# A transformer layer on one core: the second weight group in six transfers, and a new order of the first ten units

## The chip, the cores and the metric

The kernel runs on one core of a Trainium2 chip. Five engines work side by side, each through its own instruction queue in order, and wait for each other only at semaphores: TensorE (PE, matrix products into PSUM), VectorE (DVE), ScalarE (ACT), GpSimd (POOL) and SyncE (SP), whose queue issues the DMA transfers. The metric is the time of one execution in microseconds (us) on the device.

## The reference, cut to what matters

For four sequences of 256 tokens and 256 channels, with `f` (the side input) and `cond` (64 numbers per sequence), the layer computes

```python
def cond_ref(r, f, w, u, time_emb):          # two-sided linear recurrence over tokens
    tf = sigmoid(sum(time_emb))
    decay = exp(-exp(w)) * (0.5 + 0.5 * tf)
    ek, ekv = exp(f), exp(f) * f
    num = forward_scan(ekv) + backward_scan(ekv) - ekv + exp(u + f) * f
    den = forward_scan(ek) + backward_scan(ek) - ek + exp(u + f)
    return sigmoid(r) * num / max(den, 1e-8) * (0.8 + 0.2 * tf)

y = cond_ref(x, f, cond_w, cond_u, cond)
k, q, v = (einsum('ihd,bpd->biph', W, y) for W in (W_K, W_Q, W_V))   # 16 heads of 128
attn = softmax(causal(k q) / sqrt(128))
x = x + W_O @ concat(attn v)
y2 = cond_ref(x, f, cond2_w, cond2_u, cond)
gates = softmax over the top 2 of 8 of (y2 @ gate_w)
out = x + sum_e gates[e] * (y2 @ expert_w[e] + expert_b[e])
```

All inputs and outputs are float32.

## The kernel before

**Tiling.** Attention goes in 16 blocks, each a group of four heads for one sequence; `BLOCKS` begins (group 0, sequence 0), (1, 0), (0, 1), (1, 1). A block has four units, one head each, so units 0 to 3 are group 0 of sequence 0, units 4 to 7 group 1 of the same sequence, and unit 8 is the first that needs sequence 1. Every float32 product is made of three products of a high and a low part: ScalarE copies a value to its high part, VectorE or GpSimd subtracts to get the low part.

**One unit u.** TensorE: `project_qk(u)` (q and k into `psQK`), `scores(u)`, `turn(u)` (transposes the probabilities into `psT`), `values(u)` (into `psZ`); per block two value projections `project_v(i, t)` into `psV` and two halves `output(i, c)` into `psO`. ScalarE: `qk_high`, `exps` (exponentials), `shares` (division by the sum; of the second half only for units 0 to 3, GpSimd has the others), `pT_high`, `z_high`, `v_high`. VectorE: `maxima` (mask and row maximum, lines 882 to 886), `reciprocals` (line 891), `qk_low` (895), `v_low` (899), `pT_low` (904), `z_low` (909). GpSimd: `shares` (433) and `z_last` (439), an addition that finishes the low part of z. A first half of the output needs `z_last` of all four units of its block.

**Weights.** The buffer `raw` holds one group's four matrices as they come from HBM. For each part (a head of q and k, or half of v or o) ScalarE's `refill` copies the high part (line 519) and GpSimd's `refill` subtracts (398). Only then may SP load the next group's part into `raw`: `load_qk(1)` waits until all four q/k parts of group 0 are subtracted, `load_v(1)` until both v parts are. Group 1 is needed from unit 4 on.

**Conditions.** There are eight computations of y, two kinds for four sequences. Number 0 is done before everything else. Number n = 1 is y of sequence 1, n = 2 that of sequence 2. VectorE makes forward scans of the denominator (`xd`) and numerator (`xn`, lines 774), backward scans (`gd`, `gn`, 777), `den` (848), two long reciprocals (`r0`, `r1`, 854) and `y` (860). ScalarE scales in between (`sxd`, `sxn`), makes `e1` and copies y's high part (`yhi`, 600); GpSimd makes `ekv`, a clamp (412), `den` (417), `eukv` (421), `num` (426) and `y_low` (445).

**Order.** The loop over units is written out for each engine: within unit u there are places "M" (middle), "V" (VectorE's, after the reciprocal) and "E" (end), at which the tables `COND_..._AT`, `REFILL_ACT` and `REFILL_POOL` put pieces of the conditions and refills. TensorE's order is written out by hand and is the same in both kernels.

Of the kernel before, what the change touches and what calls it, by code (L numbers as in the profile page):

```python
# [83 lines left out]
    ("qk", 1, 0, 0, "E"),  # L84
    ("qk", 1, 1, 0, "E"),
    ("v", 1, 0, 1, "M"),
    ("qk", 1, 2, 1, "E"),
    ("v", 1, 1, 1, "M"),
    ("qk", 1, 3, 3, "E"),
# [28 lines left out]
    ("o", 0, 0, 2, "E"),  # L118
    ("o", 0, 1, 6, "E"),
    ("qk", 1, 0, 0, "M"),  # L120
    ("qk", 1, 1, 0, "M"),
    ("v", 1, 0, 0, "M"),
    ("qk", 1, 2, 3, "M"),
    ("v", 1, 1, 3, "M"),
    ("qk", 1, 3, 3, "E"),
# [41 lines left out]
def build(nc, ctx, ap):  # L167
# [92 lines left out]
    raw_v, raw_qk, raw_o = sem("raw_v"), sem("raw_qk"), sem("raw_o")  # L260
    consts, const_step, ones_set, tsummed = sem("consts"), sem("const_step"), sem("ones_set"), sem("tsummed")
# [64 lines left out]
    def _(sp):  # L326
# [31 lines left out]
        load_qk(1)  # L358
        load_v(1)
        load_f(2, 4, in_f23)  # L360
        load_o(1)
        load_x(2, 4, in_x23)
# [18 lines left out]
    def _(pool):  # L381
# [68 lines left out]

        work = {}
# [303 lines left out]
    def _(dve):  # L755
# [264 lines left out]
        for u in range(UNITS):  # L1020
# [414 lines left out]
def lay_out(inputs):  # L1435
# [17 lines left out]
    for k, slot in enumerate(EXPERT_SLOTS):  # L1453
        weights[GROUPS, :, slot] = we[k].reshape(P, CB, GH * DH)
# [28 lines left out]
```

## Time and profile before

| | |
|---|---|
| median of 3 runs | 358.46 us (358.39 to 358.51) |
| the profiled execution | 358.29 us, of which the span from first to last instruction is 356.5 us |
| TensorE, weight loads beside it | 338.7 us busy (95%), 314.8 us (88%) |
| VectorE, ScalarE, GpSimd | 308.5 (87%), 251.7 (71%), 223.9 (63%) |
| granted TensorE clock | 1.0 over the whole span |
| idle time of TensorE from 30 to 50 us | 4.26 us |

The busy shares are averages over the span. TensorE's is 95%, and its idle time lies at the start and up to 47 us. A matmul of 256 columns has a recorded duration of about 0.28 us, but in a row of them one starts every 0.12 us. On the other engines a row's duration and the start of the next overlap by about 0.1 us.

### The profile page before, as it was taken

The numbers are of one execution on the slowest core, as the hardware profiler recorded it, in microseconds if no ns is written. First come the engines' busy times: TensorE is split into PE (matmuls) and PEld (weight loads), VectorE is DVE, ScalarE is ACT, GpSimd is POOL, SyncE is SP. The second block draws the span as 40 slices with busy tenths as digits, with TensorE's granted clock in tenths as the row PEclk, the third lists the DMA queues.
The fourth block names the chain that finished last, engine by engine and source line by source line (L and its number), as shares of the span: only waits on it lengthen the run. The fifth ranks groups of instructions, "written<-read, shape, count | busy, mean of one in ns | idle before, by whom it ended". The sixth has DMA issues, their size and how long they took to land.

```text
span 356.5 us, 7425 instructions
## 1 busy us (share of the span) xinstructions
PE 338.7 (95%) x2396; PEld 314.8 (88%) x2396; DVE 308.5 (87%) x888; ACT 251.7 (71%) x685; POOL 223.9 (63%) x237
## 2 busy tenths in 40 slices
PE   0888799999999999999999999999999999999996
PEld 0777689999999999999999999999999989888885
DVE  4988998999999999999998998898756796879865
ACT  5879887989788969887968887888757856321000
POOL 5968887855946597878957996685863635211000
PEclk9999999999999999999999999999999999999999
DMA  4570008100000000013100022100000000000000
GB/s 152 201 235 5 0 2 297 60 4 2 2 0 3 1 2 2 1 61 119 47 13 3 2 60 120 60 2 0 3 0 3 2 0 3 0 0 31 30 31 29
DMA packets 4549, 14.14 MB, mean 40 GB/s; under 512 B 776, under 2 KB 1824, under 8 KB 3872
## 3 DMA queue, kind: packets, MB, share of 16 engines
q1 hardware_dynamic: 4368, 13.67, 11.4%
q8 instruction: 20, 0.33, 0.4%
q14 instruction: 17, 0.14, 0.1%
q10 hardware_dynamic: 144, 0.01, 0.0%
HBM read 12.61 MB, written 1.05 MB: 38 GB/s over the span
## 4 chain that ended last, share of the span: by engine, by line
PE 85%; DVE 7%; ACT 4%; issue 1%; DMA 1%; POOL 0%; DVEq 0%; POOLq 0%
PE psQK L1093 10%; PE psQK L1095 10%; PE psQK L1094 9%; PE psT L1163 6%; PE psO L1093 5%; PE psS L1093 5%; PE psO L1094 4%; PE psO L1095 4%; PE psV L1093 4%; PE psZ L1179 4%; PE psV L1094 4%; PE psV L1095 4%; PE psS L1095 4%; PE psS L1094 4%; PE psS L1148 2%; PE psZ L1181 2%
## 5 line engine op out<-in xcount | busy, mean ns | idle before, releaser
L433 POOL TENSOR_SCALAR prob<-prob,rsum 128x256 f32<-128x256 f32 x60 | 60.0, 999 | 45.0 <-DVE rsum L891 44.7
L658 ACT ACTIVATE prob<-prob,ntop 128x256 f32<-128x256 f32 (+1 forms) x128 | 57.2, 449 | 33.1 <-DVE ntop L883 32.8
L1093 PE MATMUL psQK<-y_hi,w_hi 128*128 128x256 f32 x256 | 73.0, 285 | 1.9 <-DVE y_lo L813 1.0
L1095 PE MATMUL psQK<-y_hi,w_lo 128*128 128x256 f32 x256 | 72.3, 282 | 0.0
L1094 PE MATMUL psQK<-y_lo,w_hi 128*128 128x256 f32 x256 | 72.2, 282 | 0.0
L439 POOL TENSOR_TENSOR z_lo<-z_lo,z_two 128x256 fp32r<-128x256 f32 x64 | 49.0, 766 | 25.9 <-DVE z_lo L909 25.7
L398 POOL TENSOR_TENSOR w_lo<-raw,w_hi 128x512 fp32r<-128x512 f32 x40 | 52.3, 1324 | 6.0 <-ACT w_hi L519 5.9
L1093 PEld LDWEIGHTS psQK<-y_hi,w_hi 128*128 128x128 f32 x256 | 48.7, 190 | 3.9 <-POOL w_lo L398 2.0
L1094 PEld LDWEIGHTS psQK<-y_lo,w_hi 128*128 128x128 f32 x256 | 48.8, 191 | 1.2
L895 DVE TENSOR_TENSOR qk<-psQK,qk 128x512 fp32r<-128x512 f32 x64 | 43.6, 682 | 6.7 <-ACT qk L646 6.2
L1095 PEld LDWEIGHTS psQK<-y_hi,w_lo 128*128 128x128 f32 x256 | 48.8, 191 | 0.0
L646 ACT ACTIVATE qk<-psQK 128x512 fp32r<-128x512 f32 x64 | 37.5, 586 | 6.4 <-PE psQK L1095 6.0
L680 ACT ACTIVATE z_two<-psZ 128x512 fp32r<-128x512 f32 x64 | 37.8, 591 | 4.3 <-PE psZ L1182 4.3
L904 DVE TENSOR_TENSOR pT<-psT,pT 128x384 fp32r<-128x384 f32 x64 | 35.4, 553 | 4.9 <-ACT pT L673 4.7
L1093 PE MATMUL psO<-z_two,w_hi 128*128 128x256 f32 x128 | 37.6, 294 | 0.0
L1095 PE MATMUL psO<-z_two,w_lo 128*128 128x256 f32 x128 | 36.2, 283 | 0.0
L1094 PE MATMUL psO<-z_lo,w_hi 128*128 128x256 f32 x128 | 36.2, 282 | 0.0
L673 ACT ACTIVATE pT<-psT 128x384 fp32r<-128x384 f32 x64 | 30.8, 482 | 5.3 <-PE psT L1163 5.1
L1163 PE MATMUL psT<-identf,prob 128*128 128x128 f32 x192 | 32.2, 276 | 2.4 <-DVE pT L904 2.0
L665 ACT ACTIVATE prob<-prob,rsum 128x128 f32<-128x128 f32 x64 | 25.4, 397 | 4.1 <-DVE rsum L891 4.1
L1093 PE MATMUL psV<-w_hi,y_hi 128*128 128x512 f32 (+1 forms) x66 | 26.2, 398 | 0.6 <-DVE v_lo L899 0.5
L909 DVE TENSOR_TENSOR z_lo<-psZ,z_two 128x256 fp32r<-128x256 f32 x64 | 26.5, 414 | 0.2 <-ACT z_two L680 0.2
(172 smaller groups left out, 1040.0 us busy)
## 6 DMA issues: line engine op xcount, KB each, us to landing
raw<-in_weights SPq DMA_DIRECT2D x5, 1024.0 KB, 6.5
raw<-in_weights SPq DMA_DIRECT2D x10, 512.0 KB, 4.3
out<-fT SPq DMA_DIRECT2D x8, 128.0 KB, 1.7
fT<-in_fT SPq DMA_DIRECT2D x2, 256.0 KB, 5.4
xT<-in_xT SPq DMA_DIRECT2D x2, 256.0 KB, 6.6
fT<-in_fT SPq DMA_DIRECT2D x1, 512.0 KB, 5.4
xT<-in_xT SPq DMA_DIRECT2D x1, 512.0 KB, 5.2
expert_b<-in_expert_b SPq DMA_DIRECT2D x2, 8.0 KB
```

Of the source, the lines that this page charges most:

```text
L398: pool.tensor_tensor(w_view(w_lo[:, g % 2], kind, part), w_view(raw, kind, part), w_view(w_hi[:, g % 2], kind, part).bitcast(F32), ALU.sub ...
L433: pool.tensor_scalar(prob[:, k, P:3 * P], prob[:, k, P:3 * P], rsum[:, k, 1:2], None, ALU.mult).then_inc(shared, 1)
L439: pool.tensor_tensor(z_lo[:, i % 2, h], z_lo[:, i % 2, h].bitcast(F32), z_two[:, i % 2, h, 1].bitcast(F32), ALU.add).then_inc(z_ready, 1)
L646: act.activation(qk_hi[:, u % 2], psQK[u % 2][:], ACT.Copy).then_inc(qk_hi_done, 1)
L658: ins = act.activation(prob[:, k, lo:hi], prob[:, k, lo:hi], ACT.Exp, scale=-1.0, bias=ntop[:, k, q:q + 1], accum_out=ssum[:, k, q:q + 1])
L680: act.activation(z_two[:, i % 2, h], halves(psZ), ACT.Copy).then_inc(z_hi_done, 1)
L895: dve.tensor_tensor(qk_lo[:, u % 2], psQK[u % 2][:], qk_hi[:, u % 2].bitcast(F32), ALU.subtract).then_inc(qk_ready, 1)
L904: dve.tensor_tensor(pT[:, k, 1], psT[:, 0:3 * P], pT[:, k, 0].bitcast(F32), ALU.subtract).then_inc(pT_ready, 1)
L1093: pe.matmul(out, ah, bh, start=first and k == 0, stop=False)
L1094: pe.matmul(out, ah, bl, start=False, stop=False)
L1095: ins = pe.matmul(out, al, bh, start=False, stop=last and k == n - 1)
L1163: ins = pe.transpose(psT[:, n * P:(n + 1) * P], prob[:, u % 2, c * P:(c + 1) * P], identf[:])
```

## The change

The weights array is laid out so that q and k of one head are one contiguous run of 2 KB per partition. Group 1 comes in four transfers, one for each head of q and k, and two for the halves of v; each waits only for the subtraction of the same part of group 0, and has a semaphore of its own. The load of x for the last two sequences moves ahead of that of `o` of group 1.

ScalarE copies group 1's first head before the first `qk_high`, and the other three right after `qk_high(1)`; `o` of group 0 is copied in units 4 and 5 and not before unit 0. On GpSimd the subtractions move likewise, and a wait for VectorE's second numerator scan of condition 1 stands before the first of them. ScalarE and VectorE take the turned probabilities of units 0, 1 and 2 one unit earlier (at the end of, or inside, units 1, 2 and 3). `y`, `yhi` and `y_low` of condition 1 move from the middle of unit 5 to the end of unit 4.

```diff
-    1: (("xd", 0, "M"), ("xn", 0, "E"), ("gd", 1, "M"), ("gn", 2, "V"), ("den", 3, "M"), ("r0", 3, "V"), ("r1", 4, "M"), ("y", 5, "M")),
+    1: (("xd", 0, "M"), ("xn", 0, "E"), ("gd", 1, "M"), ("gn", 2, "V"), ("den", 3, "M"), ("r0", 3, "V"), ("r1", 4, "M"), ("y", 4, "E")),
...
 REFILL_ACT = (
-    ("qk", 1, 0, 0, "E"),
-    ("qk", 1, 1, 0, "E"),
...
+    ("v", 1, 0, 0, "E"),
     ("v", 1, 1, 1, "M"),
+    ("o", 0, 0, 4, "E"),
+    ("o", 0, 1, 5, "E"),
...
+        if kind == "qk" and t is raw:
+            return raw_by_head[:, part]
...
-        load_qk(1)
-        load_v(1)
+        for h in range(GH):
+            sp.wait_ge(wlo_qk, h + 1)
+            sp.dma_start(raw_by_head[:, h], ap["weights"][1, :, SLOT_Q:SLOT_K + 1].rearrange("p s c n -> p (s c n)").rearrange(
+                "p (h n) -> p h n", h=GH)[:, h].rearrange("p (s c n) -> p s c n", s=2, c=CB)).then_inc(raw_qk_second[h], 16)
+        for c in range(CB):
+            sp.wait_ge(wlo_v, c + 1)
+            sp.dma_start(raw[:, SLOT_V, c], ap["weights"][1, :, SLOT_V, c]).then_inc(raw_v_second[c], 16)
         load_f(2, 4, in_f23)
+        load_x(2, 4, in_x23)
         load_o(1)
-        load_x(2, 4, in_x23)
...
+        def after_scans():
+            pool.wait_ge(c_dve[1], 5)
...
+        at(0, "M", after_scans)
...
         first_y_high(1)
-        for part in range(2):
-            refill("o", 0, part)
+        refill("qk", 1, 0)
         qk_high(0)
         qk_high(1)
+        for h in range(1, GH):
+            refill("qk", 1, h)
         do(-1, "E")
         for u in range(UNITS):
...
-            if u >= 2:
+            if u > 4:
                 pT_high(u - 2)
             exps(u)
+            if u == 1:
+                pT_high(0)
...
             if u + 2 < UNITS:
                 qk_high(u + 2)
+            if u == 3:
+                pT_high(2)
...
             if u < TT:
                 v_high(0, u)
+            if u == 2:
+                pT_high(1)
             do(u, "E")
...
-            if u >= 2:
+            if u == 3 or u > 4:
                 pT_low(u - 2)
             do(u, "M")
+            if u == 1:
+                pT_low(0)
             reciprocals(u)
...
                 qk_low(u + 2)
+            if u == 3:
+                pT_low(2)
```

GpSimd after condition 1's first clamp, up to `y_low`. Before (398 subtracts weights, 417 `den`, 421 `eukv`, 426 `num`, 408 `ekv` of condition 2, 439 `z_last`, 445 `y_low`):

```order
L398 TENSOR_TENSOR w_lo<-raw,w_hi 128x4x128 x2
L398 TENSOR_TENSOR w_lo<-raw,w_hi 128x512
L417 TENSOR_TENSOR tiles<-tiles 128x512
L421 TENSOR_TENSOR tiles<-tiles,fT 128x512
L426 TENSOR_TENSOR tiles<-tiles 128x512
L398 TENSOR_TENSOR w_lo<-raw,w_hi 128x512
L398 TENSOR_TENSOR w_lo<-raw,w_hi 128x4x128
L398 TENSOR_TENSOR w_lo<-raw,w_hi 128x512
L408 TENSOR_TENSOR tiles<-tiles,fT 128x512
L398 TENSOR_TENSOR w_lo<-raw,w_hi 128x4x128
L439 TENSOR_TENSOR z_lo<-z_lo,z_two 128x256
L433 TENSOR_SCALAR prob<-prob,rsum 128x256
```

The same stretch after (408 now subtracts, 427 `den`, 431 `eukv`, 436 `num`, 418 `ekv`, 449 `z_last`, 455 `y_low`):

```order
L408 TENSOR_TENSOR w_lo<-raw,w_hi 128x4x128 x2
L427 TENSOR_TENSOR tiles<-tiles 128x512
L408 TENSOR_TENSOR w_lo<-raw,w_hi 128x4x128
L431 TENSOR_TENSOR tiles<-tiles,fT 128x512
L436 TENSOR_TENSOR tiles<-tiles 128x512
L408 TENSOR_TENSOR w_lo<-raw,w_hi 128x4x128
L408 TENSOR_TENSOR w_lo<-raw,w_hi 128x512 x2
L418 TENSOR_TENSOR tiles<-tiles,fT 128x512
L449 TENSOR_TENSOR z_lo<-z_lo,z_two 128x256
L443 TENSOR_SCALAR prob<-prob,rsum 128x256
L455 TENSOR_TENSOR y_lo<-tiles,y_hi 128x512
L449 TENSOR_TENSOR z_lo<-z_lo,z_two 128x256
```

`eukv` is now the third operation from `den` on, with a head's subtraction between them, and the two subtractions of v follow `num`. `y_low` stands directly ahead of `z_last` of unit 1; before it came after it. The two subtractions of `o` of group 0 stand later, on either side of the shares of unit 6.

ScalarE from the end of unit 4 into unit 5. Before (680 `z_high`, 665 `shares`, 673 `pT_high` of unit 3, 658 `exps(5)`, 652 `v_high`, 600 `yhi`):

```order
L680 ACTIVATE z_two<-psZ 128x512
L665 ACTIVATE prob<-prob,rsum 128x128
L673 ACTIVATE pT<-psT 128x384
L658 ACTIVATE prob,ssum<-prob,ntop 128x256
L658 ACTIVATE prob,ssum<-prob,ntop 128x128
L652 ACTIVATE v_hi<-psV 128x512
L600 ACTIVATE y_hi<-tiles 128x512
```

After (619 `yhi`, 538 the refill of `o`, 692 `pT_high` of unit 3):

```order
L699 ACTIVATE z_two<-psZ 128x512
L684 ACTIVATE prob<-prob,rsum 128x128
L619 ACTIVATE y_hi<-tiles 128x512
L538 ACTIVATE w_hi<-raw 128x512
L692 ACTIVATE pT<-psT 128x384
L677 ACTIVATE prob,ssum<-prob,ntop 128x256
L677 ACTIVATE prob,ssum<-prob,ntop 128x128
```

`yhi` and a refill of `o` now stand ahead of the turned probabilities of unit 3; before, `yhi` stood behind the exponentials of unit 5.

VectorE in the same place. Before (909 `z_low(1)`, 882 and 883 the maxima of unit 5, 904 `pT_low(3)`, 860 `y`, 774 the forward scans `xd` of condition 2):

```order
L909 TENSOR_TENSOR z_lo<-psZ,z_two 128x256
L882 TENSOR_TENSOR first_mask<-psS,negmask 128x128
L883 ISA prob,ntop<-psS,negmask 128x256
L883 ISA ntop 128x1
L886 ISA prob,ntop<-psS,first_mask 128x128
L886 ISA ntop 128x1
L904 TENSOR_TENSOR pT<-psT,pT 128x384
L860 SCALAR_TENSOR_TENSOR tiles<-tiles,tout,psO 128x512
L774 SCALAR_TENSOR_TENSOR tiles<-decay,tiles 128x256 x2
```

After (935 `z_low(1)`, 886 `y`, 908 to 912 the maxima, 930 `pT_low(3)`, 800 the scans):

```order
L935 TENSOR_TENSOR z_lo<-psZ,z_two 128x256
L886 SCALAR_TENSOR_TENSOR tiles<-tiles,tout,psO 128x512
L908 TENSOR_TENSOR first_mask<-psS,negmask 128x128
L909 ISA prob,ntop<-psS,negmask 128x256
L909 ISA ntop 128x1
L912 ISA prob,ntop<-psS,first_mask 128x128
L912 ISA ntop 128x1
L930 TENSOR_TENSOR pT<-psT,pT 128x384
L800 SCALAR_TENSOR_TENSOR tiles<-decay,tiles 128x256 x2
```

`y` now stands ahead of the maxima of unit 5; the forward scans follow `pT_low(3)` directly.

## Rows read from the trace of the kernel before

**Rows 1.** The profile's page, part 4: shares of the chain that ended last, by engine.

```profile
PE 85%; DVE 7%; ACT 4%; issue 1%; DMA 1%; POOL 0%; DVEq 0%; POOLq 0%
```

**Rows 2.** TensorE's waits from 47 us: us in total, times, longest us.

```profile
PE psQK L1093 <- DVE fT L979: 0.2, 1, 0.2
```

**Rows 3.** Timeline, TensorE: start us, us, engine line op, tiles, count [idle before].

```profile
46.88 0.47 PE L1093 MATMUL psV<-w_hi,y_hi 128*128 128x512 f32 x1 [0.54 <-DVE v_lo L899]
...
54.93 0.36 PE L1093 MATMUL psO<-z_two,w_hi 128*128 128x256 f32 x1
```

**Rows 4.** Timeline, VectorE, 23 to 47 us.

```profile
23.77 1.26 DVE L774 TENSOR_TENSOR_SCAN tiles<-decay,tiles 128x256 f32<-128x256 f32 x2
...
28.61 0.69 DVE L895 TENSOR_TENSOR qk<-psQK,qk 128x512 fp32r<-128x512 f32 x1 [0.72 <-ACT qk L646]
...
31.95 1.28 DVE L777 TENSOR_TENSOR_SCAN tiles<-decay,tiles 128x256 f32<-128x256 f32 x2 [0.23 <-ACT tiles L522]
...
35.02 0.56 DVE L904 TENSOR_TENSOR pT<-psT,pT 128x384 fp32r<-128x384 f32 x1 [0.47 <-ACT pT L673]
...
36.20 1.76 DVE L854 RECIPROCAL psO<-tiles 128x256 f32<-128x256 f32 x1
...
42.95 0.28 DVE L882 TENSOR_TENSOR first_mask<-psS,negmask 128x128 f32<-128x128 f32 x1
...
43.69 0.56 DVE L904 TENSOR_TENSOR pT<-psT,pT 128x384 fp32r<-128x384 f32 x1
...
44.16 0.74 DVE L860 SCALAR_TENSOR_TENSOR tiles<-tiles,tout,psO 128x512 f32<-128x512 f32 x1
...
44.82 1.27 DVE L774 TENSOR_TENSOR_SCAN tiles<-decay,tiles 128x256 f32<-128x256 f32 x2
```

**Rows 5.** Timeline, ScalarE, 20 to 46 us.

```profile
21.66 0.51 ACT L658 ACTIVATE prob<-prob,ntop 128x256 f32<-128x256 f32 x1 [1.69 <-DVE ntop L883]
...
30.53 0.52 ACT L658 ACTIVATE prob<-prob,ntop 128x256 f32<-128x256 f32 x1
...
34.50 0.48 ACT L673 ACTIVATE pT<-psT 128x384 fp32r<-128x384 f32 x1
...
44.97 0.62 ACT L600 ACTIVATE y_hi<-tiles 128x512 fp32r<-128x512 f32 x1
```

**Rows 6.** Timeline, GpSimd, to 53 us; last, line 445's min/median/max ns.

```profile
45.67 1.49 POOL L445 TENSOR_TENSOR y_lo<-tiles,y_hi 128x512 fp32r<-128x512 f32 x1 [1.52 <-ACT y_hi L600]
...
48.88 1.49 POOL L412 TENSOR_SCALAR tiles<-tiles 128x512 f32<-128x512 f32 x1
...
51.36 1.30 POOL L398 TENSOR_TENSOR w_lo<-raw,w_hi 128x512 fp32r<-128x512 f32 x1
...
52.62 0.73 POOL L439 TENSOR_TENSOR z_lo<-z_lo,z_two 128x256 fp32r<-128x256 f32 x1
...
L445 POOL TENSOR_TENSOR y_lo<-tiles,y_hi x3: 1283/1295/1494, 45.7 to 114.2; 128x512 fp32r<-128x512 f32 x3
```

**Rows 7.** SP's timeline; a stretch (TensorE busy, clock, DMA share, GB/s); line 344's landing.

```profile
17.13 0.33 SPq L331 DMA_DIRECT2D raw<-in_weights  x1
...
15.00:16.00 1.00, 0.53 (x4) 1.00 0.00 0
...
DMA to landing us min/median/max: 3.1/5.4/7.7
```

**Rows 8.** Timelines of VectorE and GpSimd, where scans meet GpSimd's work.

```profile
49.34 1.28 DVE L774 TENSOR_TENSOR_SCAN tiles<-decay,tiles 128x256 f32<-128x256 f32 x2
...
91.73 1.76 DVE L777 TENSOR_TENSOR_SCAN tiles<-decay,tiles 128x256 f32<-128x256 f32 x2
...
92.00 0.95 POOL L439 TENSOR_TENSOR z_lo<-z_lo,z_two 128x256 fp32r<-128x256 f32 x1
```

**Rows 9.** Line 1273, TensorE's first matmuls: ns min/median/max, and what it waited for.

```profile
L1273 PE MATMUL psQK<-fT,identf x20: 379/379/763, 8.8 to 14.6; 128*128 128x256 f32 x20
...
  DVE psO L774: 4.1, 1
```

More of the change, by code:

```diff
@@ L83 @@
 REFILL_ACT = (
-    ("qk", 1, 0, 0, "E"),
-    ("qk", 1, 1, 0, "E"),
-    ("v", 1, 0, 1, "M"),
-    ("qk", 1, 2, 1, "E"),
+    ("v", 1, 0, 0, "E"),
     ("v", 1, 1, 1, "M"),
-    ("qk", 1, 3, 3, "E"),
+    ("o", 0, 0, 4, "E"),
+    ("o", 0, 1, 5, "E"),
     ("o", 1, 0, 9, "M"),
@@ L117 @@
 REFILL_POOL = (
-    ("o", 0, 0, 2, "E"),
-    ("o", 0, 1, 6, "E"),
     ("qk", 1, 0, 0, "M"),
     ("qk", 1, 1, 0, "M"),
[L122 to L125, printed above, removed]
+    ("qk", 1, 2, 0, "E"),
+    ("qk", 1, 3, 2, "E"),
+    ("v", 1, 0, 2, "E"),
+    ("v", 1, 1, 2, "E"),
+    ("o", 0, 0, 6, "M"),
+    ("o", 0, 1, 6, "E"),
     ("o", 1, 0, 9, "M"),
@@ L260, in build @@
     raw_v, raw_qk, raw_o = sem("raw_v"), sem("raw_qk"), sem("raw_o")
+    raw_qk_second = [sem(f"raw_qk_second{h}") for h in range(GH)]
+    raw_v_second = [sem(f"raw_v_second{c}") for c in range(CB)]
     consts, const_step, ones_set, tsummed = sem("consts"), sem("const_step"), sem("ones_set"), sem("tsummed")
@@ L309, in cond_reciprocal @@
         return halves(psO) if n == 1 else tiles[:, n % 2, GD]
+    raw_by_head = raw[:, SLOT_Q:SLOT_K + 1].rearrange("p s c n -> p (s c n)").rearrange(
+        "p (h s c n) -> p h s c n", h=GH, s=2, c=CB)
     def w_view(t, kind, part):
+        if kind == "qk" and t is raw:
+            return raw_by_head[:, part]
         if kind == "qk":
@@ L514, in refill @@
             landed, hi = {"v": (raw_v, whi_v), "qk": (raw_qk, whi_qk), "o": (raw_o, whi_o)}[kind]
-            act.wait_ge(landed, g * 16 + 16)
+            if g == 1 and kind == "qk":
+                act.wait_ge(raw_qk_second[part], 16)
+            elif g == 1 and kind == "v":
+                act.wait_ge(raw_v_second[part], 16)
+            else:
+                act.wait_ge(landed, 16 * g if g > 1 and kind != "o" else 16 * g + 16)
             if g > 1:
@@ L1454, in lay_out @@
         weights[GROUPS, :, slot] = we[k].reshape(P, CB, GH * DH)
+    by_head = weights[:, :, SLOT_Q:SLOT_K + 1].reshape(GROUPS + 1, P, 2, CB, GH, DH).transpose(0, 1, 4, 2, 3, 5)
+    weights[:, :, SLOT_Q:SLOT_K + 1] = np.ascontiguousarray(by_head).reshape(GROUPS + 1, P, 2, CB, GH * DH)
     wu = np.stack([inputs[n].reshape(CB, P).T for n in ("L0_cond_w", "L0_cond_u", "L0_cond2_w", "L0_cond2_u")], 1)
```

4 rows, old and new, of tables (COND_ACT_AT, COND_POOL_AT) are left out of this document.

## The prediction

> **What bounds the kernel now.** I read the chain of waits first, by engine: TensorE carries 85% of it, VectorE 7%, ScalarE 4% [rows 1]. So a saving elsewhere counts only where TensorE stands still for it. TensorE's waits after 47 us come next: apart from the one that ends at 46.88, it waits 0.2 us once, late in the program [rows 2]. From 46.88 on, then, the kernel is one TensorE stream, and the question is by how much the start of that stream moves. It is the second half of the fifth unit block's value projection, `project_v(1, 1)`, and it waits for VectorE's `v_low(1, 0)` [rows 3]. Last I read the timelines of VectorE, ScalarE and GpSimd from 20 to 53 us [rows 4, 5, 6]. The reader is to see that ScalarE works without a break up to 34.98, that VectorE waits for it until 35.02, and that VectorE then runs without a break into the wait at 46.88. The duration of one row and the start of the next overlap by about 0.1 us on both engines, so I add distances from start to start.
>
> **The weights.** The three refills for heads 1 to 3 go where ScalarE stood idle for 1.69 us before the first exponentials at 21.66 [rows 5]. At 0.52 each (a copy of this size takes 0.62, less the overlap, as the one at 44.97) they need 1.56, so they fit if the last head is there by about 20.9. Its transfer leaves when the fourth subtraction of group 0 is done, at 17.13, when the old transfer left [rows 7]. A transfer of 128x512 floats landed after 3.1 us on an idle queue, and after 5.4 and 7.7 behind others; from 15 to 16 us the queue moves nothing [rows 7]. I take 3.1: landing at 20.2, cost nothing. At 5.4 the first exponentials come 1.6 us late. On SP the six issues stand ahead of the transfer of the last two blocks' f, which leaves at about the same time. The hold on GpSimd ends with the numerator scans, at 23.77 + 1.26 = 25.0 [rows 4]; behind it are two subtractions and then the denominator, which needs scans that VectorE ends just before 27.9 (28.61 less 0.72 of idle time), so the hold delays nothing.
>
> **ScalarE from 29 to 34 us.** The exponentials of unit 2 stood at 30.53 behind a refill (0.52) and a copy of turned probabilities (0.48 less 0.11) [rows 5]. Both are elsewhere now: 29.6. VectorE does not stop that: its 0.72 of idle time before 28.61 takes in the moved subtraction of turned probabilities (0.47, from 43.69 to 44.16) [rows 4]. From 30.53 to 34.50 is 3.97; with the copy for unit 1, now inside, the exponentials of unit 3 can start at 33.9. The turn of unit 1 then no longer waits, and TensorE is about 1 us ahead here. It cannot keep this, for the next waits are on VectorE.
>
> **A first collision.** The numerator's backward scans followed the exponentials of unit 2 by 1.42 (31.95 less 30.53), so they are ready at 31.0. GpSimd's product `eukv` is now the third operation after 27.9; at 1.26 each (51.36 to 52.62 [rows 6]) it runs from 30.4 to 31.7. Two rows tell what happens then: the pair of scans at 91.73 took 1.76 and not 1.26, and the addition under it 0.95, not 0.73 [rows 6, 8]. The addition waited for the first scan, the second scan for the addition, and went on 0.12 before the addition's recorded end (a single scan is 0.66, half of 1.26 and half the overlap: 91.73 + 1.76 - 0.66 = 92.83 against 92.95). So the scans start at 31.6, 0.6 late. The Trainium skill has this as a rule (SBUF — State Buffer, Who interferes with whom): a VectorE instruction with two SBUF inputs and a GpSimd instruction that reads SBUF exclude each other, and the second fully blocks. The rows agree for additions and products, but the pair at 49.34 took 1.28 while a GpSimd clamp ran from 48.88 to 50.37 [rows 6, 8]. By the rule the next such pair, which again starts under the clamp, would come up to 0.6 later and the sum would be up to 0.6 higher; by the row, nothing.
>
> From the scans the old distances hold: VectorE is through with the maxima of unit 3 2.5 us later (31.95 to 34.55, less the overlap) at 34.1, and with what stood between 35.02 and 36.20 at 35.3 [rows 4]. That is the first long reciprocal, 0.9 earlier than before. (Without the collision it is 35.1, since ScalarE then decides: the collision is worth 0 to 0.3, I take 0.2.)
>
> **VectorE and ScalarE to 47 us.** Between the first reciprocal and the end of the second y lay 44.16 + 0.74 - 36.20 = 8.70. Now the maxima (42.95 to 43.69: 0.74) and the subtraction (0.47) of units 5 and 3 come behind y, so it ends at 35.3 + 8.70 - 1.21 = 42.8, not 44.9. But on ScalarE the copy of this y, and a refill of `o`, now stand ahead of the copy of turned probabilities of unit 3. They start at 42.8, take 0.52 each and the copy 0.48 [rows 5]: VectorE gets it at 44.4, having stood idle 0.9 after its maxima at 43.5, and reaches the next forward scans at 44.85. They stood at 44.82. The lead is gone: it went into ScalarE's wait for y.
>
> **A second collision.** GpSimd starts `y_low` 0.08 after ScalarE's copy ends (45.67 against 44.97 + 0.62), at 43.5, and the addition `z_last(1)` right behind it, at 44.77. That is just before the scans, and it holds them until 45.51 - 0.12 = 45.4: 0.55 late. From these scans to `project_v(1, 1)` it is 46.88 - 44.82 = 2.06 [rows 3, 4], so this starts at 47.45, 0.57 later than before. If `y_low` takes 1.49, as its longest of three rows, and not 1.29 [rows 6], the scans go first and lose at most 0.05.
>
> **GpSimd and the first output.** `output(0, 0)` started at 54.93 [rows 3], and the addition that it needs, `z_last(3)`, was done at 52.62 + 0.73 = 53.35 [rows 6]: 1.58 to spare. Ahead of it now stands one more subtraction, 1.26, which leaves 0.3. The two pairs of scans of the third condition fall into the same stretch, and each can hold GpSimd or be held by up to 0.55: a stall between 0 and 1.26 + 2 x 0.55 - 1.58 = 0.8. I take 0.25, as the first pair starts under the clamp and the second meets the subtraction about half way.
>
> **The sum.** 0.57 + 0.25 = 0.82 later. The profiled execution took 358.29 (span 356.5 and 1.79 around it), which gives 359.11; the median of the runs, 358.46, is 0.17 above it and gives 359.28. I forecast 359.2. 0.2% of the time is 0.72 us, about what a measurement of this kernel can tell from no change; the forecast is just beyond it.
>
> **Rivals.**
> 1. VectorE takes the scans before `z_last(1)`: only 0.07 us decide it. For it speaks the 1.49 row, against it the two shorter ones. Then 44.85 + 0.05 + 2.06 = 46.96, and with a stall of 0.2: 358.7.
> 2. Neither collision costs and GpSimd is in time for the output. The y is 0.2 earlier, the scans start at 44.65: 46.71, 0.17 earlier, 358.3. Against it stands the pair at 91.73.
> 3. Not slower but faster: the lead of 0.9 at the first reciprocal lives on, because ScalarE's copy of y finds y ready. This needs y done when ScalarE has shared unit 4, at about 41.3, and decides from there: each 0.1 earlier than 42.8 is worth 0.1. With the whole lead and no collision it is 1.1 faster, 357.4. Against it: VectorE is full from 35.3 to 42.8, and y is last in that row.
> 4. Slower still: the last head lands late (1.6 at 5.4 us, partly taken up by idle time before 35 us), or TensorE's clock falls in the wait before `values(1)`, where TensorE now comes earlier and VectorE's answer hardly does. After 4.1 us of standing still its first matmuls took 763 ns, the later ones 379 [rows 9]. Work at half speed is first taken up by the waits that follow before 47 us; what is over costs, 0 to 2 us, and I take 0.5. Either way 359.7 to 360.4.
>
> **How the numbers follow.** Forecast 0.44 (its own range 358.8 to 359.7), rival 1 0.22, rival 2 0.14, rival 3 0.12, rival 4 0.08. The range leaves out most of rival 3 and the far end of rival 4: 357.8 to 360.1. Slower by over 0.2% are 0.6 of the forecast, nearly all of rival 4 and a little of rival 1: 0.38. Faster is most of rival 3 and a little of rival 2: 0.13. The rest, 0.49, is within 0.2%.
>
> **What would show it.** In the changed profile: the exponentials of unit 2 at 29.6; the backward scans at 31 us about 0.6 longer than 1.28 together; the first reciprocal at 35.3; ScalarE idle for more than 1 us before its copy of y at 42.8; a VectorE idle time of 0.9 before the subtraction of turned probabilities at 44.4; the forward scans after it 0.55 longer; TensorE's wait for `v_low` ending at 47.45; a short wait of the first output for `z_last`. A wait of ScalarE on the weights' transfers before 21 us, or y's copy starting before 42, would prove the forecast wrong.

## The result, and the profile after

The changed kernel takes 359.32 us (median of 9 runs, 359.23 to 360.48) where the kernel before takes 358.46 (358.38 to 358.79). The ratio is 1.003, with a 95% interval of 1.002 to 1.0039: slower by 0.86 us. The profiled execution took 359.29, span 357.5; that of before 358.29, span 356.5. All times after carry 0.07 us from the start of the program (ScalarE's first exponentials stand at 21.73, not 21.66).

The chain of waits of the changed kernel, page part 4, beside [rows 1]:

```profile
PE 85%; DVE 9%; ACT 2%; issue 2%; DMA 1%; POOL 0%; DVEq 0%; POOLq 0%
```

VectorE has two points more of it than before, ScalarE two less. The chain says through which engines the time runs, not where 0.86 us were lost; that the timelines show (start us, us, engine, line, operation, tiles, count, idle time before). First ScalarE from 42 us, to be held against the last line of [rows 5]:

```profile
42.86 0.63 ACT L619 ACTIVATE y_hi<-tiles 128x512 fp32r<-128x512 f32 x1 [1.13 <-DVE tiles L886]
43.39 0.61 ACT L538 ACTIVATE w_hi<-raw 128x512 fp32r<-128x512 f32 x1
43.91 0.47 ACT L692 ACTIVATE pT<-psT 128x384 fp32r<-128x384 f32 x1
```

VectorE of the changed kernel, against [rows 4]:

```profile
31.05 1.86 DVE L803 TENSOR_TENSOR_SCAN tiles<-decay,tiles 128x256 f32<-128x256 f32 x2 [0.23 <-ACT tiles L541]
...
35.34 1.76 DVE L880 RECIPROCAL psO<-tiles 128x256 f32<-128x256 f32 x1
...
44.42 0.56 DVE L930 TENSOR_TENSOR pT<-psT,pT 128x384 fp32r<-128x384 f32 x1 [0.85 <-ACT pT L692]
44.89 1.80 DVE L800 TENSOR_TENSOR_SCAN tiles<-decay,tiles 128x256 f32<-128x256 f32 x2
...
54.04 2.04 DVE L803 TENSOR_TENSOR_SCAN tiles<-decay,tiles 128x256 f32<-128x256 f32 x2
```

The reader is to see three pairs of scans that should take 1.27 and took 1.86, 1.80 and 2.04, and the 0.85 us in which VectorE waited for ScalarE, which itself had waited 1.13 for VectorE's `y`. GpSimd at the second and third of these pairs, against [rows 6]:

```profile
43.57 1.30 POOL L455 TENSOR_TENSOR y_lo<-tiles,y_hi 128x512 fp32r<-128x512 f32 x1 [1.24 <-ACT y_hi L619]
44.83 0.74 POOL L449 TENSOR_TENSOR z_lo<-z_lo,z_two 128x256 fp32r<-128x256 f32 x1
...
53.16 1.29 POOL L408 TENSOR_TENSOR w_lo<-raw,w_hi 128x512 fp32r<-128x512 f32 x1
54.42 1.12 POOL L449 TENSOR_TENSOR z_lo<-z_lo,z_two 128x256 fp32r<-128x256 f32 x1
```

`z_last(1)` starts 0.06 before the scans at 44.89, and the last subtraction of `o` is two thirds through when those at 54.04 are ready; `z_last(3)`, arriving during them, took 1.12 and not 0.73. TensorE, against [rows 3]; the third line is the next block's value projection:

```profile
47.48 0.47 PE L1123 MATMUL psV<-w_hi,y_hi 128*128 128x512 f32 x1 [1.25 <-DVE v_lo L925]
...
55.68 0.36 PE L1123 MATMUL psO<-z_two,w_hi 128*128 128x256 f32 x1
...
65.17 0.47 PE L1123 MATMUL psV<-w_hi,y_hi 128*128 128x512 f32 x1
```

Before, these stood at 46.88, 54.93 and 64.21. So TensorE is 0.60 late at the first, 0.75 at the second and 0.96 at the third (0.07 of each is the later start), and stays 0.96 to 0.98 late to the end. The last step has no wait of its own in the list of waits; it shows only when the same matmul is compared in both traces. VectorE brings it: its `v_low` for that block starts at 64.34, where it stood at 63.38.

One more collision stands between the third pair and this `v_low`: VectorE's two small products for the decay of the next kind of condition. The kernel before, then VectorE and GpSimd of the changed one:

```profile
58.53 0.35 DVE L766 TENSOR_SCALAR decay<-tf,ew_quarter 128x4 f32<-128x4 f32 x2
...
59.36 0.71 DVE L792 TENSOR_SCALAR decay<-tf,ew_quarter 128x4 f32<-128x4 f32 x2
...
59.18 0.74 POOL L449 TENSOR_TENSOR z_lo<-z_lo,z_two 128x256 fp32r<-128x256 f32 x1
```

VectorE was 0.83 late ahead of them and 1.20 behind them. They meet `z_last` only because GpSimd, which waited for VectorE behind the third pair, is 1.39 late there. In the profiles of the changed kernel and of experiments 1, 3, 6, 8 and 10 both the third pair (2.04 or more) and these products (0.70 or 0.71) are hit, and from the output to the third line above it is 9.48 or 9.49; in those of experiments 4, 7, 9, 11 and 12 neither is, and it is 9.28 or 9.29, as before. No run separates the two. An estimate from the rows: ScalarE's shares behind these products came 0.95 late, and without the second hit it would have been 0.82, by what stood ahead of them on ScalarE; so the hit makes up some 0.13 of the 0.21, and the third pair's lateness the rest.

TensorE's granted clock in the changed kernel (stretch, length, TensorE busy, count, clock, DMA share, GB/s):

```profile
40.00:41.00 1.00, 1.00 (x6) 0.62 0.00 0
41.00:42.00 1.00, 1.00 (x4) 0.50 0.00 0
42.00:43.00 1.00, 1.00 (x4) 0.50 0.00 0
43.00:44.00 1.00, 1.00 (x7) 0.67 0.00 0
```

After a wait of 1.82 us, from 36.8 to 38.62, and 1.6 us of work, the clock fell from 2.4 to 1.2 GHz for some 3.4 us; before, it stayed at 2.4. The 1.25 us wait that follows took this up: runs whose mean clock stayed at 1.0 took 359.32 and 359.34, five of 0.995 took 359.23 to 359.32. Two runs, also of 0.995, took 360.36 and 360.48; experiment 2 has a profile of what may be such a run.

### The profile page after: what moved, and what is told of

The parts are those of the page before. It is cut to its first block, busy times and chain, and to the rows that moved or that the text cites. A ratio compares the mean times of both kernels' runs of the same rounds, so it can differ in the third digit from the quotient of the medians.

```text
span 357.5 us, 7430 instructions
## 1 busy us (share of the span) xinstructions
PE 340.2 (95%) x2396; PEld 316.3 (88%) x2396; DVE 310.5 (87%) x888; ACT 252.1 (71%) x685; POOL 224.4 (63%) x237
## 4 chain that ended last, share of the span: by engine, by line
PE 85%; DVE 9%; ACT 2%; issue 2%; DMA 1%; POOL 0%; DVEq 0%; POOLq 0%
PE psQK L1123 10%; PE psQK L1125 9%; PE psQK L1124 9%; PE psT L1193 6%; PE psS L1123 5%; PE psO L1123 5%; PE psO L1124 4%; PE psO L1125 4%; PE psV L1123 4%; PE psZ L1209 4%; PE psV L1124 4%; PE psS L1125 4%; PE psS L1124 4%; PE psV L1125 4%; PE psS L1178 2%; PE psZ L1211 2%
## 5 line engine op out<-in xcount | busy, mean ns | idle before, releaser
L930 DVE TENSOR_TENSOR pT<-psT,pT 128x384 fp32r<-128x384 f32 x64 | 35.3, 552 | 5.1 <-ACT pT L692 4.8
L1209 PE MATMUL psZ<-pT,v_hi 128*128 128x512 f32 x64 | 25.7, 401 | 1.8 <-DVE z_lo L935 1.8
```

The source lines that it names most:

```text
L1209: pe.matmul(psZ[:], v_hi[:, i % 2, 0, heads], pT[:, k, :, P:3 * P], start=True, stop=False)
```

## The experiments

| | change | median us | ratio to before, 95% |
|---|---|---|---|
| | changed kernel | 359.32 | 1.0030 (1.0020 to 1.0039) |
| 1 | y copied behind the turned probabilities | 358.29 | 0.9997 (0.9989 to 1.0006) |
| 2 | no first collision | 360.50 | 1.0052 (1.0039 to 1.0064) |
| 3 | no second collision | 359.02 | 1.0017 (1.0008 to 1.0025) |
| 4 | no third collision | 359.09 | 1.0036 (1.0022 to 1.0050) |
| 5 | before, with the six transfers alone | 358.45 | 1.0001 (0.9992 to 1.0010) |
| 6 | no hold on GpSimd | 360.30 | 1.0060 (1.0046 to 1.0074) |
| 7 | 1, and the subtractions of `o` sooner | 357.63 | 0.9977 (0.9967 to 0.9986) |
| 8 | 2 mended | 359.18 | 1.0027 (1.0018 to 1.0036) |
| 9 | 7, and no first collision | 357.29 | 0.9971 (0.9959 to 0.9982) |
| 10 | y, copy and low part back | 357.98 | 0.9988 (0.9980 to 0.9997) |
| 11 | 9, scans behind `v_low` | 360.14 | 1.0064 (1.0050 to 1.0079) |
| 12 | 9 and 10 together | 357.34 | 0.9968 (0.9956 to 0.9980) |

The kernel before took 358.40 beside experiments 1 to 4, 358.41 beside 5 to 8, 358.34 beside 9 to 11 and 358.49 beside 12, so a difference of 0.1 us between runs of two such series means nothing. The profiled executions, too, begin up to 0.24 us apart (VectorE's first scan at 21.75 in the kernel before, 21.82 in the changed one, 21.99 in experiment 7), and a start time compared between two of them carries that. Each edit is against the changed kernel unless the heading says otherwise.

### 1. The copy of y behind unit 3's turned probabilities

```diff
-    1: (("sxd", 0, "E"), ("sxn", 2, "M"), ("e1", 2, "E"), ("yhi", 4, "E")),
+    1: (("sxd", 0, "E"), ("sxn", 2, "M"), ("e1", 2, "E"), ("yhi", 5, "M")),
...
-("num", 2, "E"), ("y_low", 4, "E")
+("num", 2, "E"), ("y_low", 5, "M")
```

> As the changed kernel, but ScalarE copies y of the second condition, and GpSimd takes its low part, one place later: ScalarE turns unit 3's probabilities first. VectorE's y stays at the new, earlier place. Theory (ScalarE's wait for y is the largest loss): in the changed kernel ScalarE stood 1.13 us before y at 42.86 and reached unit 3's turned probabilities at 43.91, for which VectorE waited 0.85. Now VectorE goes on at 43.57, the scans of the next condition start at 44.04, and since the low part of y comes only behind the copy, at about 45.6, and the last part of z already at 42.3, nothing of GpSimd meets them: another 0.53. TensorE's wait of 1.25 before the value projection at 47.48 goes, down to about 46.23: the kernel takes 359.32 - 1.25 = 358.1, under the kernel before. Rival A (the collisions alone cost, the wait of ScalarE lies beside other waits): scans at 44.9 as in the changed kernel, 358.8. Rival B (the transfers by parts or the slower clock of 40 to 43.5 us cost it): 359.3, no change.

Measured 358.29. VectorE, GpSimd and TensorE of this run:

```profile
44.06 1.27 DVE L800 TENSOR_TENSOR_SCAN tiles<-decay,tiles 128x256 f32<-128x256 f32 x2
...
48.70 1.61 DVE L800 TENSOR_TENSOR_SCAN tiles<-decay,tiles 128x256 f32<-128x256 f32 x2
...
52.95 2.27 DVE L803 TENSOR_TENSOR_SCAN tiles<-decay,tiles 128x256 f32<-128x256 f32 x2
...
48.57 1.49 POOL L422 TENSOR_SCALAR tiles<-tiles 128x512 f32<-128x512 f32 x1
...
52.30 1.30 POOL L408 TENSOR_TENSOR w_lo<-raw,w_hi 128x512 fp32r<-128x512 f32 x1
53.55 1.12 POOL L449 TENSOR_TENSOR z_lo<-z_lo,z_two 128x256 fp32r<-128x256 f32 x1
...
46.11 0.47 PE L1123 MATMUL psV<-w_hi,y_hi 128*128 128x512 f32 x1 [0.53 <-DVE v_lo L925]
...
54.82 0.36 PE L1123 MATMUL psO<-z_two,w_hi 128*128 128x256 f32 x1 [0.27 <-POOL z_lo L449]
```

The scans start at 44.06 as worked out and meet nothing; the value projection starts at 46.11, 1.37 sooner than in the changed kernel. 1.03 of this reaches the median, 0.88 the profiled execution. The rest went where the last experiments look: the scans at 52.95 met two GpSimd operations, and the output waits 0.27 for `z_last(3)`. So ScalarE's wait for `y`, with the collision that it causes, is the largest loss; rivals A and B fall.

### 2. No first collision

```diff
-    ("qk", 1, 2, 0, "E"),
+    ("qk", 1, 2, 2, "E"),
```

> As the changed kernel, but GpSimd's subtraction of head 2 of the second group stands behind the numerator's sum: the product eukv ends near 30.5, before VectorE's pair of backward numerator scans at 31.05. Theory (the port is shared, and VectorE has no slack from 31 to 47.5): the pair takes 1.28 instead of 1.86, each step behind it up to the value projection at 47.48 comes 0.58 sooner (reciprocal at 34.76, unit 1's values at 38.04), and the kernel takes 359.32 - 0.58 = 358.75. Rival A (the pair is short, but ScalarE's chain sets what follows): the pair 1.28, the value projection still at 47.48, 359.3. Rival B (the pair's time has nothing to do with GpSimd): still 1.86, 359.3.

Measured 360.50, slower. The pair at 30.98 took 1.27, as expected, but the reciprocal behind it started only at 34.99, 0.35 sooner: ScalarE's exponentials of unit 3 decide there. The rest was lost at a place that no theory had named (VectorE, then GpSimd's four subtractions in one row):

```profile
38.12 0.73 DVE L848 TENSOR_SCALAR tiles<-tiles 128x512 f32<-128x512 f32 x1
...
33.58 4.98 POOL L408 TENSOR_TENSOR w_lo<-raw,w_hi 128x512 fp32r<-128x512 f32 x4
```

VectorE's minimum, 0.42 in the changed kernel, met the last subtraction, and everything from 39.5 stood where it had stood. That fits 359.3, and the one run whose clock stayed at 1.0 took 359.38. The four others took 360.44 to 360.60, and the profile is of one of these:

```profile
46.00:48.00 2.00, 0.77 (x5) 1.00 0.00 0
48.00:51.50 3.50, 3.50 (x14) 0.51 0.00 0
51.50:53.00 1.50, 1.50 (x14) 1.00 0.04 11
```

Here the clock did not fall at 40 us but at 48, behind the wait before the value projection. After it there is no wait that could take up half speed, and it costs 1.1 us. This is an effect of its own, and it must be kept apart when medians are read: by the one run without it, this kernel equals the changed one. That the two runs of the changed kernel near 360.4 are of this kind is likely from their times, but no trace shows it.

### 3. No second collision

```diff
+        def after_numerator():
+            pool.wait_ge(c_dve[0], cond_base(2, COND_DVE) + 3)
...
-("num", 2, "E"), ("y_low", 4, "E")
+("num", 2, "E"), ("y_low", 5, "M")
...
+        at(5, "M", after_numerator)
```

> As the changed kernel, but GpSimd takes the low part of the second condition's y only when VectorE's numerator scans at 44.89 are through. The last part of z of unit 1, which met them, then runs near 42.3. ScalarE's wait for y stays. Theory: the pair of scans takes 1.26 instead of 1.80, the value projection starts at 46.94 instead of 47.48, and the kernel takes 359.32 - 0.54 = 358.8. Rival A (the pair is held by something else than GpSimd): 1.80 again, 359.3. Rival B (the low part of y, now to about 47.5, holds TensorE's next unit, which read it at 48.94): no gain or a loss, 359.3 or above.

Measured 359.02, 0.30 less than the changed kernel where 0.54 was expected. VectorE, then GpSimd and TensorE:

```profile
44.83 1.26 DVE L804 TENSOR_TENSOR_SCAN tiles<-decay,tiles 128x256 f32<-128x256 f32 x2
...
49.34 1.55 DVE L804 TENSOR_TENSOR_SCAN tiles<-decay,tiles 128x256 f32<-128x256 f32 x2
...
53.54 2.26 DVE L807 TENSOR_TENSOR_SCAN tiles<-decay,tiles 128x256 f32<-128x256 f32 x2
...
54.14 1.12 POOL L449 TENSOR_TENSOR z_lo<-z_lo,z_two 128x256 fp32r<-128x256 f32 x1
...
55.40 0.36 PE L1127 MATMUL psO<-z_two,w_hi 128*128 128x256 f32 x1 [0.18 <-POOL z_lo L449]
```

The collision goes (1.26), and the value projection starts at 46.89, 0.59 sooner. TensorE keeps all of this up to the output and loses 0.31 of it there, waiting for `z_last(3)`, which ends only 0.28 sooner than in the changed kernel (55.26 against 55.54). GpSimd came no earlier: the edit holds `y_low` from 43.57 to 46.17, and the clamp starts at 49.16, as it did (49.18). And the third pair still makes `z_last(3)` take 1.12; with its 0.73 it would have ended at 54.87 (an estimate), about in time. VectorE, being earlier, now reaches the pair at 49.34 0.18 behind the start of the clamp and loses 0.30, and 0.22 more at the third pair; no wait of TensorE ahead of the output shows it. So half of the gain is lost where GpSimd was late already.

### 4. No third collision

```diff
-    ("o", 0, 0, 6, "M"),
-    ("o", 0, 1, 6, "E"),
+    ("o", 0, 0, 5, "E"),
+    ("o", 0, 1, 6, "M"),
```

> As the changed kernel, but GpSimd's two subtractions of the output weights stand earlier: the first behind unit 5's shares (near 47.8) and the second before unit 6's shares (near 51.3), so that the last part of z of unit 3 ends near 54.3 instead of 55.54 and VectorE's backward scans at 54.04 meet almost nothing. Theory (of the 0.97 us that the changed kernel lost in its profile, 0.11 was the output projection's wait for the last part of z and 0.24 the value projection's wait at 65, both from here): the pair takes 1.3 to 1.4 instead of 2.04, the step of 0.35 goes, 359.0. Rival (the first subtraction now meets the scans at 49.94 instead, and what is won at one pair is lost at the other): that pair 1.5 or more, 359.2 to 359.4.

Six of ten runs took 358.92 to 359.19 and four 360.49 to 360.72, so the median of all says little; the middle of the six is 358.97, 0.35 under the changed kernel, as the theory said. No trace shows one of the four. VectorE in one of the six:

```profile
50.08 1.62 DVE L800 TENSOR_TENSOR_SCAN tiles<-decay,tiles 128x256 f32<-128x256 f32 x2
...
54.35 1.26 DVE L803 TENSOR_TENSOR_SCAN tiles<-decay,tiles 128x256 f32<-128x256 f32 x2
```

The third pair is free, the decay's products behind it take 0.36 again, and both steps of TensorE are gone. The rival's pair was hit too, and it cost VectorE 0.36, but TensorE did not wait for it: a collision costs only where VectorE is the one waited for.

### 5. The transfers alone, on the kernel before

The edit adds the six transfers, their semaphores and the layout by heads (the lines of the change above), with the load of x that goes ahead of `o`, and moves nothing else.

> The kernel before, with nothing but the second group's weights in six transfers by parts and the weights' layout by heads: the order of all ten units on every engine stays as it was. Theory (the transfers cost and give nothing): 358.4, within 0.2% of the kernel before. Rival (the six transfers, each behind GpSimd's subtraction of the part that it overwrites, or their shorter pieces, are late or slow and are the loss of 0.9 us): 359.0 to 359.3.

Measured 358.45. The transfers by parts and their layout cost nothing.

### 6. No hold

```diff
-        at(0, "M", after_scans)
```

> As the changed kernel, but without the hold that keeps GpSimd's two subtractions behind VectorE's numerator scans at 23.84. GpSimd, idle for 2.55 us there, starts the first at 22.6 and the second near 23.9. Theory (one shared port, GpSimd first): the pair of scans starts or ends about 1.1 us later, unit 1's maxima at 26.4 instead of 25.29; ScalarE, full from 26 to 38, takes on most of it, while the product eukv ends at about 29 and no longer meets the scans at 31.05 (0.58 back); near 47.5 some 0.4 us remain: 359.7. Rival A (the pair is not held, GpSimd waits): 1.26 for the pair, 359.3 or, with eukv out of the way, 359.0. Rival B (the hold itself is a loss, since GpSimd stands idle for 2.55 us): 358.8 or less.

Measured 360.30: 1.0 slower, where I expected 0.4. VectorE, then GpSimd:

```profile
23.91 2.52 DVE L799 TENSOR_TENSOR_SCAN tiles<-decay,tiles 128x256 f32<-128x256 f32 x2
...
32.09 1.86 DVE L802 TENSOR_TENSOR_SCAN tiles<-decay,tiles 128x256 f32<-128x256 f32 x2 [0.23 <-ACT tiles L540]
...
22.80 3.09 POOL L408 TENSOR_TENSOR w_lo<-raw,w_hi 128x512 fp32r<-128x512 f32 x2
```

The pair took 2.52 instead of 1.26. My expectation that `eukv` would get out of the way was wrong: GpSimd's denominator, ahead of it, waits for VectorE's scans, so all three moved back by 1.0 together and the first collision came with them, 1.86 again. The hold gains about 1 us.

### 7. Experiment 1 with the output weights sooner

```diff
-    ("o", 0, 0, 4, "E"),
+    ("o", 0, 0, 3, "E"),
...
-    ("o", 0, 0, 6, "M"),
-    ("o", 0, 1, 6, "E"),
+    ("o", 0, 0, 4, "M"),
+    ("o", 0, 1, 6, "M"),
```

> As the first experiment (y copied behind unit 3's turned probabilities), and the output weights of the first group earlier: ScalarE copies the first part in its idle time at 38.4, GpSimd takes its low part near 41.0 and that of the second part before unit 6's shares, near 50.1. In the first experiment unit 3's and 4's values stood 0.75 us ahead of the kernel before and unit 5's only 0.12, since VectorE's scans at 52.95 took 2.27 under GpSimd's last subtraction, and the last part of z of unit 3 ended at 54.67. Theory (the lead is lost to that collision alone): the scans take about 1.3, the output projection starts near 54.2, the lead of 0.7 lasts to the end: 358.29 - 0.6 = 357.7, faster than both kernels. Rival A (the lead is lost at another place: the scans at 48.70 under the clamp, or ScalarE): 358.2 to 358.3. Rival B (the subtraction at 41 holds unit 4's shares and with them TensorE): 358.5 or more.

Measured 357.63, as the theory said, and faster than both kernels. VectorE:

```profile
48.76 1.59 DVE L800 TENSOR_TENSOR_SCAN tiles<-decay,tiles 128x256 f32<-128x256 f32 x2
...
53.00 1.25 DVE L803 TENSOR_TENSOR_SCAN tiles<-decay,tiles 128x256 f32<-128x256 f32 x2
```

The lead of 0.7 at unit 3's values is still 0.57 twenty units later. What experiment 1 lost, it lost at the third pair; rival A's pair under the clamp is as long as it was.

### 8. No first collision, mended

```diff
-    ("qk", 1, 2, 0, "E"),
-    ("qk", 1, 3, 2, "E"),
+    ("qk", 1, 2, 2, "E"),
+    ("qk", 1, 3, 3, "E"),
```

> As the second experiment (head 2's subtraction behind the numerator's sum, so that the scans at 31 meet nothing), and head 3's subtraction behind the next condition's product, so that GpSimd stands idle when VectorE takes the minimum at 38.1; in the second experiment that minimum took 0.73 instead of 0.42 under the last of four subtractions, and the lead of 0.28 that was left at 38.1 was gone. Theory: the minimum takes 0.36 to 0.42, the second reciprocal starts at 39.2, and the value projection at 47.2 instead of 47.48: 359.32 - 0.3 = 359.0. Rival A (VectorE's lead is lost at another place): 359.3. In either case a run in which TensorE's clock falls behind the wait before that projection, as in most runs of the second experiment, takes 1.1 us more.

The minimum is back at its length:

```profile
38.21 0.42 DVE L848 TENSOR_SCALAR tiles<-tiles 128x512 f32<-128x512 f32 x1
```

The value projection starts at 47.28, 0.20 sooner, and the kernel takes 359.18, 0.14 less than the changed one (two of eleven runs took 360.2 and 360.3). The intervals of the two overlap. Alone, the first collision, 0.58 long, is worth no more than this: ScalarE would have held VectorE anyway.

### 9. Experiment 7 without the first collision

```diff
-    ("qk", 1, 2, 0, "E"),
+    ("qk", 1, 2, 0, "M"),
...
-        at(0, "M", after_scans)
...
             at(u, place, refill, kind, g, part)
+            if (kind, g, part) == ("qk", 1, 0):
+                at(0, "M", after_scans)
```

(against experiment 7)

> As the seventh experiment (y copied behind the turned probabilities, the output weights sooner), and the first collision gone as well: GpSimd takes head 0's subtraction at once, in its idle time at 22.65, and holds only heads 1 and 2 behind VectorE's numerator scans, so that the product eukv ends near 30.5 and nothing stands between 30.5 and 32.3. Theory: head 0's subtraction ends at 23.9 and costs the scans at 23.84 at most 0.1; the scans at 31.05 take 1.27 instead of 1.86, of which ScalarE's exponentials of unit 3 let 0.3 through, as in the eighth experiment; the value projection that started at 46.18 starts near 45.9, and the kernel takes 357.63 - 0.25 = 357.4. Rival A (head 0's subtraction holds the scans at 23.84 for its whole length, as without the hold): 357.6 or above. Rival B (the 0.3 is lost behind 46): 357.6.

Measured 357.29. TensorE:

```profile
45.74 0.47 PE L1124 MATMUL psV<-w_hi,y_hi 128*128 128x512 f32 x1 [0.53 <-DVE v_lo L926]
```

The value projection starts at 45.74 instead of 46.18, 0.23 of which is the earlier start of this profiled execution. The medians differ by 0.34, and by 0.27 when each is set against the kernel before beside it: the theory's 0.25. Head 0's subtraction cost the scans at 23.78 0.2 (1.46 instead of 1.26) where at most 0.1 was expected.

### 10. y back

```diff
-("r1", 4, "M"), ("y", 4, "E")
+("r1", 4, "M"), ("y", 5, "M")
```

(and the two lines of experiment 1)

> As the changed kernel, but y of the second condition, its copy and its low part all back at their places of the kernel before (unit 5, behind unit 3's turned probabilities). Theory (what costs is ScalarE's place for the copy; VectorE does the same work in another order, so where y itself stands matters little): as the first experiment, 358.3, the scans of the next condition at 44.1. Rival (y sooner is itself worth something, since the copy then never waits): 358.5 to 358.8.

Measured 357.98: 0.31 better than experiment 1 (0.25 against the kernel before beside each), so both my theory and the rival were wrong, and `y` sooner is a loss by itself. ScalarE's exponentials of unit 5, VectorE's pair under the clamp, and TensorE's first output:

```profile
42.67 0.51 ACT L677 ACTIVATE prob<-prob,ntop 128x256 f32<-128x256 f32 x1
...
48.64 1.25 DVE L800 TENSOR_TENSOR_SCAN tiles<-decay,tiles 128x256 f32<-128x256 f32 x2
...
54.38 0.35 PE L1123 MATMUL psO<-z_two,w_hi 128*128 128x256 f32 x1
```

In experiment 1 these exponentials start at 43.50 after 0.77 of idle time: `y` (0.74) stood ahead of their maxima, and the copy of `y` then came behind them, at 44.87, later than here (44.04). So `y_low` comes sooner (44.73 against 45.57) and the clamp too (47.94 against 48.57); the pair at 48.64 starts 0.70 behind it and is free, and the third pair takes 2.04 and not 2.27. TensorE gains from this between the value projection and the output: 8.35 lie between them, 8.71 in experiment 1. The value projection itself starts at 46.03, hardly sooner than there (46.11), but in this profile the clock fell at 40 us and TensorE does not wait for `v_low` at all, so what the exponentials alone are worth is not shown. The rest of the change, then, without any of its moves of `y`, is 0.1% faster than the kernel before.

### 11. The scans behind the values' low part

```diff
-    2: (("min", 3, "E"), ("xd", 5, "M"), ...
+    2: (("min", 3, "E"), ("xd", 5, "E"), ...
```

(against experiment 9)

> As the ninth experiment, and VectorE's numerator scans of the third condition (1.26 us at 44.1) behind the low part of unit 4's value projection instead of ahead of it. TensorE's last wait of note in the seventh experiment was the 0.52 before 46.18, for that low part. Theory: the wait goes, the low part is bounded by ScalarE's copy of the values at 44.4 to 45.0, TensorE gains 0.3 to 0.5 and the kernel takes 357.0. Rival (VectorE's next maxima, 0.9 us later behind the scans, hold unit 6's exponentials and TensorE waits there): 357.5 or more.

Measured 360.14; the rival, and more. VectorE, then TensorE:

```profile
46.66 1.98 DVE L801 TENSOR_TENSOR_SCAN tiles<-decay,tiles 128x256 f32<-128x256 f32 x2
...
50.30 2.37 DVE L801 TENSOR_TENSOR_SCAN tiles<-decay,tiles 128x256 f32<-128x256 f32 x2
...
54.33 0.47 PE L1210 MATMUL psZ<-pT,v_hi 128*128 128x512 f32 x1 [2.38 <-DVE z_lo L936]
```

Removed from a quiet place, the scans met GpSimd, and so did the next pair. In this profile, in which the clock fell at 40 us, the wait before the value projection is gone, and one of 2.38 stands behind it. Two of the six runs took 361.42 and 361.55.

### 12. Experiments 9 and 10 together

The edit is experiment 9's and experiment 10's line on `y`.

> As the ninth experiment (no first collision, the output weights sooner), and y with its copy and its low part back at their places of the kernel before, as in the tenth. In the tenth unit 5's exponentials started at 42.67 instead of 43.50 with y sooner, since y no longer stood ahead of their maxima, and it took 357.98 where the first experiment took 358.29. Theory (the gains add): 357.29 - 0.2 to 0.3 = 357.05. Rival (in the ninth experiment the lead is already bounded by ScalarE's and TensorE's own work up to 46, so that the tenth's 0.3 is in it): 357.3.

Measured 357.34, the rival's 357.3: the gains do not add. In its profile TensorE has no wait left between 38.4 us and the end of the output at 58; in experiment 9's two remain, of 0.56 and 0.53. But its clock stood at 1.2 GHz from 40 to 42 us, where experiment 9's stayed at 2.4, and half speed fills waits by itself. So the rival's reason, that TensorE's and ScalarE's own work bounds both, is not shown. Experiment 9 has the lower median and experiment 12 the lower ratio; no run tells them apart.

## Why the prediction was right, and the step that failed

- **The weights and the hold.** Cost nothing, as said: ScalarE's three copies follow each other at 19.94 without a wait, experiment 5 is level with the kernel before, and without the hold it is 1.0 worse. The heads landed after 2.9 to 3.2 us (3.1 was taken). The 5.4 us that stood against it was misread: it belongs to a transfer twice as large, the last two sequences' f.
- **ScalarE to 34 us.** Exponentials of unit 2 at 29.65 (said: 29.6), of unit 3 at 34.07 (33.9).
- **First collision.** 0.58 long (0.6), the reciprocal at 35.34 (35.3). It was said to be worth 0.2 of the time; experiment 8 gives 0.14 and experiment 9 about 0.3, both near what these runs can tell.
- **VectorE and ScalarE to 47 us.** `y` ends at 42.83 (42.8), ScalarE idle 1.13 before its copy, VectorE idle 0.85 (0.9), scans at 44.89 (44.85). Experiment 1 shows that the lead went there. What this step did not see is that `y` ahead of the maxima of unit 5 holds ScalarE's exponentials as well, and with them, once the copy of `y` stands behind them, `y_low` and the clamp: 0.25 to 0.31 between experiments 1 and 10.
- **Second collision.** 1.80 for the pair (0.55 late; it is 0.53) and the value projection at 47.48 (47.45). `y_low` took 1.30, so rival 1 did not come. The price was taken as if it stood alone: with the collision gone the value projection came 0.59 sooner, but only 0.30 reached the end.
- **GpSimd and the first output: the step that failed.** A stall of 0.25 at the output was predicted. The output lost 0.15 against the value projection before it, and 0.21 more came ten microseconds later, at the value projection at 65.17. The place was wrong because the prediction asked only when GpSimd would be ready for TensorE, with each pair of scans a possible delay to GpSimd. The pair at 54.04 lost 0.78, the decay's products at 59.36 another 0.36, and it was VectorE's lateness that TensorE met next.
- **The sum.** 0.53 at the value projection and 0.36 from there on, where 0.57 and 0.25 were said; with the 0.07 of the later start this is the profile's 0.96. The medians differ by 0.86, the sum was 0.82. That they come so close is partly luck: the two terms miss in opposite directions, and 0.25 was a choice between 0 and 0.8.
- **The rule against the row.** The pair at 49.94 took 1.25 while a clamp ran from 49.18 to 50.67. The Trainium skill states that the second of two such instructions fully blocks (SBUF — State Buffer, Who interferes with whom), by which the pair would have waited for 50.67. For products, subtractions and additions the traces agree with this up to 0.15 us; for the clamp they do not.
- **Rival 4.** The clock did fall, 1.6 us behind the wait before `values(1)`, and the wait before 47 us took it up, so it does not enter the median. Where it falls later it costs 1.1 (experiment 2), not 0.5. The row of 763 against 379 ns does not show half speed: the granted clock stands at 1.0 there. The changed kernel's matmuls of 512 columns from 40.6 us do, at 0.63 us each, where 0.39 or 0.40 was usual.

## What to carry to other kernels

Moving a producer sooner on one engine helps only if its consumer's engine does not now stand in order behind it: ask, for each moved instruction, what the consuming engine has queued behind the wait, and what the producer pushed back on its own engine. When operations of two engines can exclude each other, price a shift by walking all later meetings, since a lead of half a microsecond moves each of them and may make new ones. Single effects do not add up; try the combinations.

## What the runs showed of the hardware

- **A GpSimd clamp holds VectorE's scans for a fixed time only.** The clamp takes 1.49. When scans were ready 0.13, 0.18, 0.11, 0.15 and 0.14 us after its start (experiments 1, 3, 4, 7, 9), the pair took 1.61, 1.55, 1.62, 1.59 and 1.59, that is 0.29 to 0.36 over 1.26: in all five as if the scans were held until about 0.47 after the clamp began. Ready 0.46, 0.70 and 0.76 after it (before [rows 6, 8], experiment 10, changed kernel), they took 1.28, 1.25 and 1.25. A product or an addition holds them to 0.14 or 0.15 before its recorded end (changed kernel: the pair at 31.05 under the product from 30.49, that at 44.89 under `z_last`). These waits show as longer records of VectorE, not as waits at a semaphore.
- **VectorE's one-input operations are held too.** The minimum of 128x512 floats took 0.42 alone and 0.73 beside a subtraction (experiment 2); the decay's two products, of 128x4 floats each, took 0.35 alone and 0.71 beside `z_last` (kernel before and changed kernel).
- **When the clock falls decides what it costs.** At 1.2 GHz from 40.2 to 43.7 us, ahead of a wait, nothing (changed kernel); from 48 to 51.5, behind the last wait, 1.1 us (experiment 2, against its run at 2.4 GHz). Runs that took 1.0 to 1.8 us more than the others came in the changed kernel and in experiments 2, 4, 6 and 8, which wait 1.2 us before the value projection at 47 us, and in experiment 11, which waits 2.38 at 54. None came in the kernel before and in experiments 1, 3, 5, 7, 9, 10 and 12, which wait 0.72 there or less. A trace shows this only for experiment 2, and why one run falls so and the next does not stays open.
